# Attention with fp32 split into two parts: where the probabilities are transposed, which PSUM bank takes the third value tile, and who computes the mean squares

## The chip, the cores and the metric

The kernel runs on 1 core of one Trainium2 chip, as one launch. The metric is the device time of that launch in microseconds (us); before the change it is 1468.19 us, the median of 3 runs (1468.01 to 1470.72).

## The reference

A cross-attention layer and a mixture-of-experts layer, both with layer norm ahead and the input added behind. The host does no arithmetic. Cut to what matters here:

```python
x = x + xattn(layernorm(x), ctx, mask)      # x (16, 112, 512), ctx (16, 375, 512), mask (1, 112, 375)
x = x + ffn(layernorm(x))                   # 8 experts, one for each token, and a shared expert
def xattn(h, c, mask):                      # 16 query heads of 128, 4 key/value heads
    q = rmsnorm(split(h @ Wq + bq), qn_w); k = rmsnorm(split(c @ Wk + bk), kn_w); v = split(c @ Wv + bv)
    p = softmax(q @ k.T / sqrt(128) + mask, axis=-1)   # one key head for 4 query heads
    return merge(p @ v) @ Wo
```

## The kernel before

Each fp32 operand of a large product is split into a "high" part (rounded by ScalarE on copying) and a "low" part (the rest, a subtraction on VectorE), and a product is three matmuls (`products`, lines 289 to 291): high times high, high times low, low times high. All order on each engine is written out by hand, with semaphores between the engines; every engine works its own list in order. SP issues nearly all DMAs.

**The query stage** (0 to about 247 us) walks 56 units: 14 tiles of 128 tokens by 4 groups of 4 heads. For unit u, TensorE projects (`project_q`, 12 matmuls of 512 columns), VectorE adds the bias (`q_bias`), ScalarE squares and sums (`q_square`), VectorE turns the sums into mean squares (`q_meansq`, line 1317), GpSimd raises them to the power -0.5 (`q_root`, line 1082), VectorE scales (`q_scale`), TensorE transposes (`turn_q`, in the next unit but one's step), and ScalarE and VectorE split the result (`qT_high`, `qT_low`), which goes to DRAM. Between these stand the layer norm and transposition of the next tiles of x (`ln_measure` and `ln_apply` in steps u % 8 of 2 to 5, `turn_x` and the split of the result in steps u % 8 = 6 and 7), the splits of Wq (`wq_high`, `wq_low`: groups 1, 2, 3 in units 0, 2, 4; stage buffers of 1 MB), of Wk and Wv, of the first context, and the first batch's keys (K_UNITS) and values (V_UNITS).

**The attention stage** (247 to about 937 us) walks 64 slots: 16 batches b by 4 key heads g, s = 4 b + g. In slot s TensorE computes the scores of 4 query heads (`score`, banks `score_ps` 0 and 1 in turn; head h waits for `masked` of head h - 2), between them pieces of the projections of the next batch's keys and values (`fill`: `project_k`, `project_v`), the transposition of the last key tile (`turn_k`), the product of probabilities and values of the slot before (`pv`), another piece of projection, and last the transposition of this slot's own probabilities (`turn_p`, line 1589). VectorE adds the mask and takes the maximum (`highest`, line 1395), negates it (`negate`, for the head before), and makes the low parts of the transposed probabilities (`low_p`, line 1458) ahead of each of the first three heads; then it normalises the exponentials (`weigh`, in two halves), and does the low parts of keys and values, the key bias, the mean squares of the keys (`k_meansq`, line 1333), and low parts of the next context. ScalarE copies the high parts of the probabilities (`high_p`), takes the exponentials (line 1212), then `v_high` or `kT_high`, the key squares (`k_square`), the output (`out_of`, which waits for `pv`) and the high part of a context tile. GpSimd does `k_norm`: power, then a multiplication of 125 x 512 (line 1089). In slots 5 to 20 ScalarE and VectorE also split Wo (`wo_hi`, `wo_lo`; line 1443), one piece a slot.

A batch has three key tiles and three value tiles of 125 rows. All key tiles go through PSUM bank `k_ps`, all value tiles through `v_ps`: value tile 0 is projected in slots g = 0 and 1, tile 1 in g = 2 and in the first fill of g = 3, tile 2 in the second and third fills of g = 3. A value tile may start when the low part of the one before has been read out of the bank. `probs` is one buffer of 112 x 4 x 375.

In the last batch the fills are the output projection of the first token tiles (`project`, banks `k_ps`, `v_ps`, `score_ps`), whose left operand is loaded back from DRAM and split (`at_high`, `at_low`). The routing and expert stages behind (937 us to the end) are untouched by the change.

The lines that carry the order of the slot on TensorE:

```python
def slot(b, g, s):
    score(b, g, s, (0, 1)); fill(b, g, 0); score(b, g, s, (2, 3)); fill(b, g, 1)
    if g > 0 and b < B - 1: turn_k(b + 1, g - 1, s)
    if s > 0: pv(s - 1)
    fill(b, g, 2)
    turn_p(b, g, s)
```

## Time and profile before

| | us |
|---|---|
| median of 3 runs (lowest, highest) | 1468.19 (1468.01, 1470.72) |
| the profiled execution | 1465.6 |
| its span, first to last instruction | 1463.9 |
| TensorE busy | 1358.2 (93%) |
| VectorE busy | 1004.6 (69%) |
| ScalarE busy | 811.1 (55%) |
| GpSimd busy | 269.3 (18%) |
| mean granted TensorE clock | 0.982 |

The profiled execution lies 2.6 us under the median of the runs. Busy shares are of the span. An engine with a high share need not be the one that sets the time of a stage: the waits of TensorE inside a stage say what it lacked. A matmul is pipelined, so the time from one start to the next is what it costs, not its duration. "Stage" below always means a stretch of the span in us.

### The profile page before, as it was taken

Reading aid. Unit: us, or ns where it says so; the run is one execution under the profiler, and the core shown is the slowest. Engines: PE = TensorE matmul, PEld = TensorE weight load, DVE = VectorE, ACT = ScalarE, POOL = GpSimd, SP = SyncE. Lnnn points to the kernel's source line nnn. Section 1 sums busy time; section 2 is a strip of 40 time slices with the busy share of each in tenths; the row PEclk is TensorE's granted clock in tenths of the full one; section 3 lists DMA queues with packets and bytes.
Section 4 is the critical chain, followed back from the end, with each engine's and each line's share of the span. In section 5 each row is a group of like instructions: output and inputs, shape, how many; then the busy total and the mean of one; then the engine's idle time right before and its main releaser. Section 6 shows DMA issues by size and latency. Waiting matters only on the chain. (4 is left out here: it accounts for less than half of the span.)

```text
span 1463.9 us, 21971 instructions
## 1 busy us (share of the span) xinstructions
PE 1358.2 (93%) x6791; PEld 1123.0 (77%) x6791; DVE 1004.6 (69%) x2643; ACT 811.1 (55%) x2259; POOL 269.3 (18%) x276
## 2 busy tenths in 40 slices
PE   5889999999989999999999999989999998999995
PEld 4677777878777788888888888778887886777773
DVE  5788766777777777777777776544435333899994
ACT  4565545666656666666666665322212112799994
POOL 1233332111111111111111120000000111133333
PEclk9999999999999999999999999999999998999998
DMA  5746644557332232323333234354426226774331
GB/s 190 231 146 193 190 137 129 160 149 191 71 88 78 79 97 79 97 62 93 87 88 97 79 80 123 101 196 129 130 80 238 88 87 216 224 229 129 79 77 29
DMA packets 245661, 184.59 MB, mean 126 GB/s; under 512 B 110903, under 2 KB 207787, under 8 KB 245546
## 3 DMA queue, kind: packets, MB, share of 16 engines
q1 hardware_dynamic: 232234, 155.80, 36.0%
q0 software_dynamic: 5824, 12.97, 3.8%
q10 hardware_dynamic: 7488, 14.43, 2.9%
q8 instruction: 55, 0.90, 0.3%
q14 instruction: 60, 0.49, 0.1%
HBM read 118.65 MB, written 66.35 MB: 126 GB/s over the span
## 5 line engine op out<-in xcount | busy, mean ns | idle before, releaser
L1212 ACT ACTIVATE probs<-probs,small 112x375 f32<-112x375 f32 x256 | 154.1, 603 | 146.9 <-DVE small L1400 146.9
L409 DVE TENSOR_TENSOR chunk_lo<-expert_sb,chunk_hi 128x512 fp32r<-128x512 f32 x252 | 160.4, 686 | 16.6 <-ACT chunk_hi L404 15.8
L404 ACT CAST chunk_hi<-expert_sb 128x512 fp32r x252 | 146.4, 620 | 29.6 <-PE o_ps L291 10.7
L1087 POOL TENSOR_TENSOR small<-small,minus_half 125x4 f32<-125x4 f32 x48 | 48.6, 1012 | 520.7 <-DVE small L1333 520.7
L1395 DVE CUSTOM_DVE_ANT_0 probs<-score_ps,mask_sb 112x375 f32<-112x375 f32 x256 | 137.4, 538 | 9.0 <-PE score_ps L291 9.0
L289 PE MATMUL score_ps<-kT_hi,qT_hi 128*112 128x376 f32 x256 | 95.2, 372 | 14.7 <-DVE small L1395 12.9
L289 PE MATMUL v_ps<-wv_hi,ctx_hi 128*125 128x512 f32 x192 | 80.0, 416 | 21.3 <-DVE v_lo L1344 21.3
L1408 DVE TENSOR_SCALAR probs<-probs,small 112x375 f32<-112x375 f32 x256 | 94.8, 413 | 4.5
L1157 ACT ACTIVATE k_squares<-k_sb 125x128 bf16<-125x128 f32 x192 | 57.0, 298 | 73.0 <-DVE k_sb L1328 73.0
L1458 DVE TENSOR_TENSOR pT_lo<-pT_ps,pT_hi 125x448 fp32r<-125x448 f32 x128 | 79.0, 618 | 19.5 <-ACT pT_hi L1243 19.5
L291 PE MATMUL score_ps<-kT_hi,qT_lo 128*112 128x376 f32 x256 | 86.0, 336 | 0.0
L290 PE MATMUL score_ps<-kT_lo,qT_hi 128*112 128x376 f32 x256 | 86.0, 336 | 0.0
L1082 POOL TENSOR_TENSOR small<-small,minus_half 128x4 f32<-128x4 f32 x56 | 58.4, 1043 | 125.6 <-DVE small L1317 125.3
L1147 ACT ACTIVATE q_squares<-q_sb 128x128 bf16<-128x128 f32 x224 | 66.1, 297 | 27.6 <-DVE q_sb L1305 27.5
L289 PE MATMUL score_ps<-wq_hi,at_hi 128*128 128x512 f32 x192 | 78.7, 410 | 0.0
L291 PE MATMUL v_ps<-wv_hi,ctx_lo 128*125 128x512 f32 x192 | 76.8, 400 | 0.0
L290 PE MATMUL v_ps<-wv_lo,ctx_hi 128*125 128x512 f32 x192 | 76.7, 400 | 0.0
L1589 PE MATMUL pT_ps<-ident,probs 112*125 112x112 f32 x512 | 76.1, 271 | 0.1
L289 PE MATMUL k_ps<-wk_hi,ctx_hi 128*125 128x512 f32 x192 | 76.1, 396 | 0.0
L290 PE MATMUL k_ps<-wk_lo,ctx_hi 128*125 128x512 f32 x192 | 76.0, 396 | 0.0
L291 PE MATMUL score_ps<-wq_hi,at_lo 128*128 128x512 f32 x192 | 76.0, 396 | 0.0
L291 PE MATMUL k_ps<-wk_hi,ctx_lo 128*125 128x512 f32 x192 | 76.0, 396 | 0.0
(230 smaller groups left out, 3830.2 us busy)
## 6 DMA issues: line engine op xcount, KB each, us to landing
q_hi<-qo_hi SPq DMA_DIRECT2D x56, 256.0 KB, 2.3
q_lo<-qo_lo SPq DMA_DIRECT2D x56, 256.0 KB, 2.8
qT_hi<-q_hi SPq DMA_DIRECT2D x64, 224.0 KB, 3.5
qT_lo<-q_lo SPq DMA_DIRECT2D x64, 224.0 KB, 3.5
attended<-o_sb SPq DMA_DIRECT2D x64, 224.0 KB, 2.4
at_raw<-attended SPq DMA_DIRECT2D x14, 1024.0 KB, 5.5
ctx_raw<-ctxT SPq DMA_DIRECT2D x16, 750.0 KB, 4.7
xs_rows<-zeros SPq DMA_DIRECT2D x4, 1344.0 KB, 7.6
```

Of the source, the lines that this page charges most:

```text
L289: nc.tensor.matmul(out, a[0], b[0], start=start, stop=False)
L290: nc.tensor.matmul(out, a[0], b[1], start=False, stop=False)
L291: return nc.tensor.matmul(out, a[1], b[0], start=False, stop=stop)
L404: nc.scalar.copy(chunk_part[k % RING][0][:], chunk_of(held, k)).then_inc(chunk_hi, 1)
L409: nc.vector.tensor_tensor(chunk_part[k % RING][1][:], chunk_of(held, k), chunk_part[k % RING][0][:].bitcast(F32), ALU.subtract).then_inc(c ...
L1082: nc.gpsimd.tensor_tensor(q_rs, q_ms, minus_half[:], ALU.pow).then_inc(q_rsqrt, 1)
L1147: last = nc.scalar.activation(q_squares[:, at], q_sb[u % 3][:, at], ACT.Square, accum_out=q_ss[:, h:h + 1])
L1212: nc.scalar.activation(probs[:, h, :], probs[:, h, :], ACT.Exp, bias=neg_top[:, h:h + 1], accum_out=total[:, h:h + 1]).then_inc(exped, 1)
L1395: nc.vector.tensor_tensor_reduce(probs[:, h, :], score_ps[h % 2][0:S, 0:SE], mask_sb[:], 1.0, LOWEST, ALU.add, ALU.max, top[:, h:h + 1]).t ...
L1408: nc.vector.tensor_scalar(probs[:, h, :], probs[:, h, :], inv_total[:, h:h + 1], None, ALU.mult).then_inc(p_normed, 1)
L1458: nc.vector.tensor_tensor(pT_part[1][:, t, :], pT_bank[t][0:TK, 0:G * S], pT_part[0][:, t, :].bitcast(F32), ALU.subtract).then_inc(pT_lo, 1)
L1589: last = nc.tensor.transpose(pT_bank[t][0:TK, h * S:(h + 1) * S], probs[:, h, t * TK:(t + 1) * TK], ident[0:S, 0:S])
```

## The change

Six edits, in one:

1. `probs` becomes two buffers, taken by slots in turn (the second lies over `q_sb`, so slot 1 waits until all queries are transposed). `turn_p` of slot s - 1 stands in slot s, behind the scores of heads 0 and 1, no more at the end of its own slot; it waits for all four heads at once. On VectorE the three `low_p` stand together, behind heads 0 and 1, and each `negate` stands right behind its own `highest`.
2. Value tile 2 goes through `k_ps` (`v_bank`): it waits for the third key tile's bias and no more for value tile 1's low part; in return key tile 0 of the next batch waits for value tile 2's low part. `v_high(b, 2)` becomes the first step of ScalarE in slot g = 0, `v_low(b, 2)` stands behind `highest` of head 0 there.
3. The mean squares of queries and keys are computed on GpSimd, ahead of the power; VectorE's steps for it go.
4. The Wq splits: group 1 ahead of the loop, groups 2 and 3 in units 1 and 3 (before: units 0, 2, 4); SP loads group 2 ahead of x tiles 2 and 3, and the bias has a semaphore for each group.
5. `turn_x` and the split behind it go from steps u % 8 = 6 and 7 to 4 and 6.
6. The first batch's value tiles 1 and 2 are projected behind the unit loop, each ahead of one of the last two `turn_q`; the context tiles of batch 1 that follow them move along.

The diff, cut to its core:

```diff
-K_UNITS, V_UNITS = (46, 48, 50), (51, 53, 55)
+K_UNITS, V_AT = (46, 48, 50), 53
...
-        probs = a_sb("probs", [S, G, SE])
+        probs_even = a_sb("probs0", [S, G, SE])
...
+        with ExitStack() as brief:
+            probs = [probs_even, sb("probs1", [S, G, SE], F32, brief)]
...
+        v_bank = (v_ps, v_ps, k_ps)
...
-        wide_loaded, bq_loaded = [sem(f"wide_loaded{c}") for c in range(KC)], [sem(f"bq_loaded{i}") for i in range(2)]
+        wide_loaded, bq_loaded = [sem(f"wide_loaded{c}") for c in range(KC)], [sem(f"bq_loaded{i}") for i in range(NKV)]
...
+                pe.wait_ge(v_lo, KT * B)
...
             def load_bq(g):
-                sp.dma_start(bq_sb[:, q_cols(g)], bq_rows[0:1, q_cols(g)].broadcast_to([128, G * HD])).then_inc(bq_loaded[min(g, 1)], 16)
+                sp.dma_start(bq_sb[:, q_cols(g)], bq_rows[0:1, q_cols(g)].broadcast_to([128, G * HD])).then_inc(bq_loaded[g], 16)
...
+            sp.wait_ge(w_lo, KC)
+            load_wq(2)
...
-            load_bq(3)
-            sp.wait_ge(w_lo, KC)
-            load_wq(2)
...
+            load_bq(3)
...
             for u in range(UNITS + 2):
...
             def q_root(u):
+                pool.wait_ge(q_squared, u + 1)
+                wait(pool, q_rsqrt, u)
+                nc.gpsimd.tensor_scalar(q_ms, q_ss, 1.0 / HD, RMS_EPS, ALU.mult, ALU.add).then_inc(q_mean, 1)
...
             def k_norm(b, t):
...
+                pool.wait_ge(k_squared, n)
+                wait(pool, k_rsqrt, n - 1)
+                nc.gpsimd.tensor_scalar(k_ms, k_ss, 1.0 / HD, RMS_EPS, ALU.mult, ALU.add).then_inc(k_mean, 1)
...
             def v_high(b, t):
...
-                nc.scalar.copy(v_part[b % 2][0][:, t, :], v_ps[0:TK, :]).then_inc(v_hi, 1)
+                nc.scalar.copy(v_part[b % 2][0][:, t, :], v_bank[t][0:TK, :]).then_inc(v_hi, 1)
...
+            wq_high(1)
...
             for u in range(UNITS + 2):
...
-                if u in (0, 2, 4):
-                    wq_high(u // 2 + 1)
+                if u in (1, 3):
+                    wq_high(u // 2 + 2)
...
-                if u % 8 in (6, 7) and u < UNITS - 8:
-                    xT_high(2 * (u // 8 + 1) + u % 8 - 6)
+                if u % 8 in (4, 6) and u < UNITS - 8:
+                    xT_high(2 * (u // 8 + 1) + u % 8 // 2 - 2)
...
-                if u in V_UNITS:
-                    v_high(0, V_UNITS.index(u))
-                if u - 1 in V_UNITS[:2]:
-                    ctx_high(1, V_UNITS.index(u - 1))
+                if u == V_AT:
+                    v_high(0, 0)
+                if u == UNITS:
+                    v_high(0, 1)
+                    ctx_high(1, 0)
...
             def slot(b, g, s):
...
+                if g == 0:
+                    v_high(b, 2)
...
-                    nc.scalar.activation(probs[:, h, :], probs[:, h, :], ACT.Exp, bias=neg_top[:, h:h + 1],
+                    nc.scalar.activation(probs[s % 2][0:S, h, :], probs[s % 2][0:S, h, :], ACT.Exp, bias=neg_top[:, h:h + 1],
...
-                if g == 0 and 0 < b:
-                    v_high(b, 2)
...
+                if s == 0:
+                    ctx_high(1, 1)
...
             def q_bias(u):
...
-                if u in (0, 2):
-                    dve.wait_ge(bq_loaded[u // 2], (16, 48)[u // 2])
+                if u in (0, 2, 4, 6):
+                    dve.wait_ge(bq_loaded[u // 2], 16)
...
-            def q_meansq(u):
-                dve.wait_ge(q_squared, u + 1)
-                wait(dve, q_rsqrt, u)
-                nc.vector.tensor_scalar(q_ms, q_ss, 1.0 / HD, RMS_EPS, ALU.mult, ALU.add).then_inc(q_mean, 1)
...
-            def k_meansq(b, t):
-                n = KT * b + t
-                dve.wait_ge(k_squared, n + 1)
-                nc.vector.tensor_scalar(k_ms, k_ss, 1.0 / HD, RMS_EPS, ALU.mult, ALU.add).then_inc(k_mean, 1)
...
             def v_low(b, t):
...
-                nc.vector.tensor_tensor(v_part[b % 2][1][:, t, :], v_ps[0:TK, :], v_part[b % 2][0][:, t, :].bitcast(F32),
+                nc.vector.tensor_tensor(v_part[b % 2][1][:, t, :], v_bank[t][0:TK, :], v_part[b % 2][0][:, t, :].bitcast(F32),
...
+            wq_low(1)
             for u in range(UNITS + 2):
...
-                if u in K_UNITS:
-                    k_meansq(0, K_UNITS.index(u))
...
-                if u < UNITS:
-                    q_meansq(u)
-                if u in (0, 2, 4):
-                    wq_low(u // 2 + 1)
+                if u in (1, 3):
+                    wq_low(u // 2 + 2)
...
-                if u % 8 in (6, 7) and u < UNITS - 8:
-                    xT_low(2 * (u // 8 + 1) + u % 8 - 6)
+                if u % 8 in (4, 6) and u < UNITS - 8:
+                    xT_low(2 * (u // 8 + 1) + u % 8 // 2 - 2)
...
-                if u in V_UNITS:
-                    v_low(0, V_UNITS.index(u))
-                if u - 1 in V_UNITS[:2]:
-                    ctx_low(1, V_UNITS.index(u - 1))
+                if u == V_AT:
+                    v_low(0, 0)
+                if u == UNITS:
+                    v_low(0, 1)
+                    ctx_low(1, 0)
...
             def highest(s, h):
...
-                nc.vector.tensor_tensor_reduce(probs[:, h, :], score_ps[h % 2][0:S, 0:SE], mask_sb[:], 1.0, LOWEST,
+                nc.vector.tensor_tensor_reduce(probs[s % 2][0:S, h, :], score_ps[h % 2][0:S, 0:SE], mask_sb[:], 1.0, LOWEST,
...
                 for h in (2 * half, 2 * half + 1):
-                    nc.vector.tensor_scalar(probs[:, h, :], probs[:, h, :], inv_total[:, h:h + 1], None, ALU.mult).then_inc(p_normed, 1)
+                    nc.vector.tensor_scalar(probs[s % 2][0:S, h, :], probs[s % 2][0:S, h, :], inv_total[:, h:h + 1], None, ALU.mult).then_inc(p_normed, 1)
...
             def slot(b, g, s):
...
-                for h in range(G):
-                    if h < KT and s > 0:
-                        low_p(s - 1, h)
+                if s == 1:
+                    dve.wait_ge(q_turned, UNITS)
+                for h in (0, 1):
...
-                    if h > 0:
-                        negate(s, h - 1)
+                    if h == 0 and g == 0:
+                        v_low(b, 2)
+                    negate(s, h)
+                if s > 0:
+                    for t in range(KT):
+                        low_p(s - 1, t)
+                for h in (2, 3):
+                    highest(s, h)
...
-                negate(s, G - 1)
+                    negate(s, h)
...
-                if g == 0 and 0 < b:
-                    v_low(b, 2)
...
-                if g < KT and ahead:
-                    k_meansq(b + 1, g)
...
+                if s == 0:
+                    ctx_low(1, 1)
...
+                    if t == 0:
+                        wait(pe, v_lo, n)
...
             def project_v(b, t, chunks):
...
-                    wait(pe, v_lo, n)
+                    if t == 2:
+                        pe.wait_ge(k_biased, n + 1)
+                    else:
+                        wait(pe, v_lo, n - t)
+                        if t == 1:
+                            pe.wait_ge(v_lo, n)
...
-                    last = products(pe, v_ps[0:TK, :], [a[:, c, t * TK:(t + 1) * TK] for a in ctx_part],
+                    last = products(pe, v_bank[t][0:TK, :], [a[:, c, t * TK:(t + 1) * TK] for a in ctx_part],
...
-                if u % 8 in (6, 7) and u < UNITS - 8:
-                    turn_x(2 * (u // 8 + 1) + u % 8 - 6)
+                if u % 8 in (4, 6) and u < UNITS - 8:
+                    turn_x(2 * (u // 8 + 1) + u % 8 // 2 - 2)
...
-                if u in V_UNITS:
-                    project_v(0, V_UNITS.index(u), range(KC))
-            for u in range(UNITS - 2, UNITS):
-                turn_q(u)
+                if u == V_AT:
+                    project_v(0, 0, range(KC))
+            for t in (1, 2):
+                project_v(0, t, range(KC))
+                turn_q(UNITS - 3 + t)
...
-            def turn_p(b, g, s):
-                for heads in (range(G // 2), range(G // 2, G)):
-                    pe.wait_ge(p_normed, 4 * s + heads.stop)
-                    for t in range(KT):
-                        if 0 in heads:
-                            wait(pe, pT_lo, KT * (s - 1) + t + 1)
-                            if t == 2 and g > 0 and b < B - 1:
-                                pe.wait_ge(kT_lo, KT * (b + 1) + g)
-                        for h in heads:
-                            last = nc.tensor.transpose(pT_bank[t][0:TK, h * S:(h + 1) * S], probs[:, h, t * TK:(t + 1) * TK], ident[0:S, 0:S])
-                        if G - 1 in heads:
-                            last.then_inc(p_turned, 1)
+            def turn_p(s):
+                b, g = s // NKV, s % NKV
+                pe.wait_ge(p_normed, 4 * s + 4)
+                for t in range(KT):
+                    wait(pe, pT_lo, KT * (s - 1) + t + 1)
+                    if t == 2 and g > 0 and b < B - 1:
+                        pe.wait_ge(kT_lo, KT * (b + 1) + g)
+                    for h in range(G):
+                        last = nc.tensor.transpose(pT_bank[t][0:TK, h * S:(h + 1) * S], probs[s % 2][0:S, h, t * TK:(t + 1) * TK], ident[0:S, 0:S])
+                    last.then_inc(p_turned, 1)
...
             def slot(b, g, s):
...
+                if s > 0:
+                    turn_p(s - 1)
...
-                turn_p(b, g, s)
...
             def tail():
+                turn_p(4 * B - 1)
...
```

## Rows read from the trace of the kernel before

**Rows 1.** Windows: span, busy PE PEld DVE ACT POOL, clock, DMA share, GB/s

```profile
10.90:51.60 40.70, 31.31 (x131) 24.82 (x129) 25.99 (x60) 18.45 (x67) 8.13 (x9) 0.92 0.63 202
...
307.90:492.40 184.50, 166.52 (x867) 138.63 (x866) 141.73 (x412) 113.89 (x341) 26.35 (x25) 0.98 0.41 108
```

**Rows 2.** Waits of TensorE: waited for, us in total, times, longest us

```profile
PE v_ps L289 <- DVE v_lo L1344: 21.3, 29, 1.2
PE score_ps L289 <- DVE small L1395: 12.9, 26, 1.0
PE o_ps L289 <- DVE wq_lo L1285: 9.4, 3, 3.6
PE score_ps L1498 <- DVE q_sb L1311: 8.3, 8, 1.7
...
PE turn_ps L1480 <- DVE xT_lo L1275: 5.7, 5, 2.6
```

**Rows 3.** Timeline of TensorE, slots 32 to 36: start, duration, instruction, idle before

```profile
596.34 0.40 PE L289 MATMUL score_ps<-kT_hi,qT_hi 128*112 128x376 f32 x1
...
604.99 0.59 PE L1589 MATMUL pT_ps<-ident,probs 112*125 112x112 f32 x4
...
606.22 0.41 PE L289 MATMUL score_ps<-kT_hi,qT_hi 128*112 128x376 f32 x1
...
616.01 0.41 PE L289 MATMUL score_ps<-kT_hi,qT_hi 128*112 128x376 f32 x1
...
626.02 0.41 PE L289 MATMUL score_ps<-kT_hi,qT_hi 128*112 128x376 f32 x1
...
631.15 0.50 PE L289 MATMUL v_ps<-wv_hi,ctx_hi 128*125 128x512 f32 x1 [1.23 <-DVE v_lo L1344]
...
637.56 0.41 PE L289 MATMUL score_ps<-kT_hi,qT_hi 128*112 128x376 f32 x1
```

**Rows 4.** Timeline of VectorE, slots 33 and 35

```profile
606.99 0.62 DVE L1458 TENSOR_TENSOR pT_lo<-pT_ps,pT_hi 125x448 fp32r<-125x448 f32 x1
...
617.00 0.61 DVE L1458 TENSOR_TENSOR pT_lo<-pT_ps,pT_hi 125x448 fp32r<-125x448 f32 x1
...
631.02 0.54 DVE L1395 CUSTOM_DVE_ANT_0 probs<-score_ps,mask_sb 112x375 f32<-112x375 f32 x1
...
631.67 0.15 DVE L1405 RECIPROCAL small<-small 112x2 f32<-112x2 f32 x1
```

**Rows 5.** Timeline of ScalarE, slot 33: the step behind the last exponential

```profile
612.02 0.66 ACT L1168 ACTIVATE kT_hi<-turn_ps,kw_sb 128x500 fp32r<-128x500 f32 x1
```

**Rows 6.** Timeline of VectorE, slots 6 and 7, with pieces of Wo

```profile
310.11 0.61 DVE L1458 TENSOR_TENSOR pT_lo<-pT_ps,pT_hi 125x448 fp32r<-125x448 f32 x1
...
321.58 0.61 DVE L1458 TENSOR_TENSOR pT_lo<-pT_ps,pT_hi 125x448 fp32r<-125x448 f32 x1
```

**Rows 7.** Tile wq_lo: duration of a piece of Wo's low part, ns min/median/max

```profile
L1443 DVE TENSOR_TENSOR wq_lo<-wide_raw,wq_hi x16: 684/1428/1531, 308.9 to 481.9; 128x512 fp32r<-128x512 f32 x16
```

**Rows 8.** Timeline of GpSimd and VectorE: key multiplication and first piece of Wo

```profile
308.60 1.04 POOL L1089 TENSOR_TENSOR k_sb<-k_sb,small 125x512 f32<-125x512 f32 x1
...
308.86 1.33 DVE L1443 TENSOR_TENSOR wq_lo<-wide_raw,wq_hi 128x512 fp32r<-128x512 f32 x1
```

**Rows 9.** Windows, slot 7: the granted clock (the number behind GpSimd's)

```profile
325.00:332.00 7.00, 6.29 (x24) 5.28 (x25) 3.66 (x12) 3.25 (x9) 0.00 (x0) 0.76 0.37 96
```

**Rows 10.** Timeline of TensorE: unit 2, and the end of the query stage

```profile
22.23 0.76 PE L289 MATMUL o_ps<-wq_hi,xT_hi 128*128 128x512 f32 x1 [3.56 <-DVE wq_lo L1285]
...
245.01 0.66 PE L1498 MATMUL score_ps<-ident,q_sb 128*128 128x128 f32 x4 [1.75 <-DVE q_sb L1311]
...
247.43 0.62 PE L289 MATMUL score_ps<-kT_hi,qT_hi 128*112 128x376 f32 x1 [1.77 <-DVE qo_lo L1321]
```

**Rows 11.** Groups of GpSimd: its one small tensor-scalar; busy us, mean ns

```profile
L507 POOL TENSOR_SCALAR token_i<-block_in 128x1 int32<-128x1 f32 x21 | 8.1, 385 | 21.3 <-DMA block_in<-xs_rows 20.0
```

**Rows 12.** Timeline of ScalarE, end of slot 59

```profile
883.27 1.91 ACT L326 CAST at_hi<-at_raw 128x2048 fp32r<-128x2048 f32 x1 [0.78 <-DMA at_raw<-attended]
```

## What the change will do: the prediction

> **What bounds the kernel now.** I read the page first, then the windows by stage, the waits of TensorE, and the timelines of TensorE and VectorE through one batch. TensorE is the most loaded engine, but the windows show two stretches where it is well under its span: 31.3 of 40.7 us in the first units of the query stage, at a granted clock of 0.92, and 166.5 of 184.5 us in slots 6 to 21, where the pieces of Wo are split [rows 1]. The waits of TensorE name what it lacks [rows 2]: the low part of a value tile (21.3 us, 29 times, at most 1.2), a free score bank (12.9 us, 26 times), Wq's low parts (9.4 us, 3 times), scaled queries (8.3 us) and the split of x (5.7 us). The timeline of one batch shows the price in place [rows 3]: slot 33 (g = 1) has no wait and takes 606.22 to 616.01, 9.79 us; slot 34 takes 10.01; slot 35 (g = 3), with the same number of matmuls, takes 11.54 because value tile 2 waits 1.23 us for tile 1's low part; slot 32 (g = 0) takes 9.88. A wait thus costs more than its idle time: 11.54 - 9.79 = 1.75 us for 1.23.
>
> Beside TensorE runs a second loop, VectorE and ScalarE handing work to each other. From slot 33's first `low_p` to slot 34's it is 617.00 - 606.99 = 10.01 us [rows 4]: longer than TensorE's 9.79, so it already sets slot 34. In the slots with a piece of Wo it is 321.58 - 310.11 = 11.47 us [rows 6], and there it is the bound in three slots of four.
>
> **The change, part by part.** The sum is against the profiled execution (1465.6 us, span 1463.9), which lies 2.6 us under the median of the runs.
>
> *Value tile 2 in the key bank.* Its wait goes, since the third key tile's bias was added a slot earlier. What is late next in slot g = 3 is nothing on TensorE up to 9.8 us, the length of slot 33. There are 10 such slots outside the Wo stretch, 1.75 each, and slot 59 with about 1.2: 18.7 us. The short wait in g = 0 (29 waits are 15 of 1.23 and 14 of about 0.2 [rows 2]) goes with `v_low(b, 2)` moved to the head of the slot: 10 slots at 0.2 to 0.5, I take 0.4, 4 us. The new wait that comes for it: the next batch's first key tile, 2.3 us into the slot (two scores about 1.0, and `turn_p` 606.22 - 604.99 = 1.23 [rows 3]), needs that low part. Behind the first `highest` it should end 2.0 to 2.1 us into the slot. Cover is 0.2 us; without it the wait returns at 0 to 0.5 us a batch.
>
> *`turn_p` one slot later, from a second buffer.* No wait of TensorE for normalised probabilities stands in rows 2, so the move by itself removes no idle time. It costs no matmul (the same 12 transpositions). What it does is to change the VectorE-ScalarE loop. Before, the exponentials came behind three `low_p` and two `highest`, and from the first `low_p` to the end of the last exponential it was 612.02 - 606.99 = 5.03 us [rows 4, 5]. Now VectorE does two `highest` with their own `negate`, three `low_p`, and two more. A `highest` with a `negate` that waits for it is 631.67 - 631.02 = 0.65 us [rows 4]; a `low_p` about 0.54; so the last head is negated 4.3 us on and its exponential done at 4.9. The loop becomes 10.01 - 0.1 = 9.9 us against TensorE's 9.8. But VectorE may now run up to 3 us behind the slot's start before TensorE feels it (head 3's scores come 4.2 us into the slot and need head 1's maximum), and slots g = 3 (no key bias, no key squares) and g = 0 (no `kT_low`) give it back. So outside the Wo stretch I take TensorE's own time: 0.2 us in each of 11 slots g = 2, 2.2 us. `pv` now stands 1.2 us later in its slot, and behind it on ScalarE `out_of`, the copy of a value or context tile, and the exponentials. In g = 1 and 2 the key squares end about 10.0 us into the slot and `pv` at 8.5, so 1.5 us of cover remains. The mean squares' waits go from VectorE as well, but they stood beside this same chain (ScalarE's `out_of` and copy ran meanwhile), so I give nothing for them.
>
> Sum outside the Wo stretch: 18.7 + 4 + 2.2 = 24.9 us; bounds 18 (half the g = 0 and g = 2 share, new waits of 0.4 in ten batches) to 27.
>
> *Slots with Wo.* Four batches' worth took 184.5 us, 46.1 each. TensorE alone would take 3 x 9.8 + 9.4 = 38.8. The new loop: g = 1 and 2 by 0.1 shorter, 11.15 and 11.37 [rows 6]; g = 0 without `kT_low`, 10.7; g = 3 without the key steps and with an unblocked piece of Wo, 9.1: together 42.3 us. That is 3.8 a batch, 15 us. About 3 of it is clock: in slot 7, behind a 1.2 us wait, the granted clock is 0.76 over 7 us [rows 9], half speed for part of it, and slot 15 is as long (14.5 us against 13.0 of slots 11 and 19). The waits that remain (about 1 us in g = 0, 1.5 in g = 3) can drop it again. Bounds: 7 us (only the value waits and their restart, 4 x 1.75) to 24 (below).
>
> *Pieces of Wo and GpSimd.* A piece takes 0.68 us at least, 1.43 at the median [rows 7]; the long ones lie over the key multiplication, which starts at 308.60 just before the piece at 308.86 [rows 8]. With the mean squares on GpSimd the multiplication comes 0.33 to 0.55 us behind the squares in place of 0.37 plus the same power, by bounds of 0.2 to 0.4 for the new instruction (mean of the nearest row 0.385 us [rows 11], which writes integers). So it still starts first, by 0.1 us at the tight end. The Trainium skill, page SBUF - State Buffer, section Who interferes with whom, has an exclusive lock between a VectorE instruction with two SBUF inputs and a GpSimd instruction that reads SBUF: the one that starts first blocks the other wholly. By this rule, and the trace agrees (1.33 against 0.68), a small delay of the multiplication would turn the order round; that is a rival below.
>
> *The start.* Group 1 of Wq is split ahead of the loop. It delays the first bias by about 2 us, which TensorE doesn't feel (unit 1 covers it). The wait of 3.56 us at unit 2 [rows 10] goes, as do most of the other two of rows 2's 9.4, and the half clock behind two of them (about 1.3 each). Loads: group 2's load passes two x loads on SP's queue; those have until unit 2's layer norm, over 10 us. What is late next: with no gap left, units 2 to 7 wait for scaled queries behind the 2.3 us low parts of Wq, and `turn_x` in steps 4 and 6 for the layer norm just ahead of it, 0.6 to 1.4 us each, by hand 6 us in all. Net gain 6 us, bounds 2 to 11.
>
> *`turn_x` and mean squares in the other units.* Of the 5.7 us for the split of x [rows 2] I take 2.6 off (two waits of 1.3), of the scaled-query waits 1; but GpSimd has the mean squares behind the layer norm's root where that stands first in its list, 14 units by 0.2 to 0.4, of which TensorE feels about a quarter: +1. Net 2.5, bounds -1 to 5.
>
> *The end of the query stage.* The 1.75 us wait at 245.01 is now filled with a value projection; the one at 247.43 (1.77) stays, since the first scores still wait for the last query's low part [rows 10]. With one gap instead of two the first scores run at full clock, about 1.4 us. The first slot's key projection now waits about 1 us for `v_low`. Net 2.5, bounds 0 to 5.
>
> *The last batch.* `at_high` waits for its load [rows 12], whose issue on SP stands behind `out_of`, now later in the slot while the slots are shorter; and `project` into `k_ps` now also waits for the last value low part. Slot 60 longer by 2, slot 63 shorter by 1: +1, bounds -1 to +4.
>
> Sum: 24.9 + 15 + 6 + 2.5 + 2.5 - 1 = 49.9 us. 1465.6 - 50 = 1415.6 for the profiled execution; on the median of the runs, 1468.2 - 50 = 1418.
>
> **The rivals.** (a) *The lock turns round*: the pieces of Wo start before the key multiplication. 12 pieces lose 0.75 us: 9 us more, 1409. For it: a margin of 0.1 us; against: the multiplication is already queued when the context's low part ends. Chance 0.12. (b) *The Wo slots keep their loop*: waits for the key bank in g = 0 and dropped clocks eat the 0.1, and only 7 of 15 us come: 1426. For it: rows 6 and 9. Chance 0.17. (c) *The start gives nothing*: loads and the queries' scaling are the bound there, DMA being busy for 63% of that stage [rows 1]: 6 to 8 us less, 1425. Chance 0.12. (d) *Slower*: ScalarE's list closes through `pv`. If `out_of` becomes the last thing ahead of the value or context copy, each slot's loop grows by the 1.23 us that `pv` was moved, to 11.1 us: a batch would take 44.5 in place of 41.2, +3.3 in 10.7 batches, +1 in the four Wo batches, less 11 of the query stage: 1468 + 35 + 4 - 10 = 1497. It decides once `pv` ends over 1.5 us later than I put it. Against it: in rows 4 and 5 the key path, not `pv`, leads to the low part. Chance 0.04. (e) *The change doesn't do what it says*: the new wait of the key bank takes the place of the old one of the value bank and all else is hidden, 1467. Chance 0.02.
>
> **How the numbers follow.** Forecast 0.53, (a) 0.12, (b) 0.17, (c) 0.12, (d) 0.04, (e) 0.02. A measurement of this kernel can tell about 0.2% (3 us) from no change. Faster: all but (d) and (e), 0.94; same 0.02; slower 0.04. The range: the forecast's own bounds, terms not all at one end, 1408 to 1429; with (a), (b) and (c) and their mixtures 1405 to 1436.
>
> **What would show it.** No wait of value matmuls for `v_lo` in TensorE's waits, and slots g = 3 of 9.8 us; four slots outside the Wo stretch of 38.8 to 39.0 us. In the Wo stretch 42 us for four slots, `highest` of head 0 starting 2 to 4 us into the slot, pieces of Wo still at 1.3 to 1.5 us (0.68 is rival a). Unit 8 at about 45.5 us in place of 51.6. The routing and expert stages as long as before. Wrong if matmuls of `k_ps` in g = 0 wait for `v_lo` over 0.5 us, if ScalarE's `out_of` waits for `pv` and the copy behind it is what VectorE waits for, or if slot 60 exceeds 17 us.

## The result, and the profile after

The changed kernel takes 1425.67 us (median of 4 runs, 1424.52 to 1426.32) against 1468.1 us for the kernel before on the same chip: a ratio of 0.9709, 95% interval 0.9692 to 0.9726. The forecast was 1418, 1405 to 1436: the sign and the range held, the gain was 42.4 us in place of 50. The profiled execution has a span of 1422.8 us at a mean granted clock of 0.984 (before: 1463.9 and 0.982), so its gain is 41.1 us.

Where it went is read from TensorE's timeline, by the starts of units and slots in both traces:

| stretch | before | after | gain | forecast |
|---|---|---|---|---|
| start to unit 8 | 51.6 | 46.8 | 4.8 | 6 |
| units 8 to 45 | 142.2 | 143.1 | -0.9 | 2.5 |
| unit 46 to slot 0's end | 62.9 | 59.9 | 3.0 | 2.5 |
| slots 1 to 5 and 22 to 59 | 443.0 | 419.6 | 23.4 | 24.9 |
| slots 6 to 21 (Wo) | 184.5 | 170.7 | 13.8 | 15 |
| slot 60 to the first router matmul | 60.7 | 63.8 | -3.1 | -1 |
| the rest | 518.9 | 518.8 | 0.1 | 0 |

The waits of TensorE after (same columns as [rows 2]):

```profile
PE turn_ps L1486 <- DVE x_sb L1284: 12.0, 10, 6.5
PE score_ps L1504 <- DVE q_sb L1325: 9.3, 10, 2.3
PE k_ps L292 <- DVE v_lo L1348: 8.1, 6, 4.8
PE score_ps L292 <- DVE small L1397: 7.3, 7, 1.2
...
PE turn_ps L1486 <- DVE xT_lo L1289: 2.6, 1, 2.6
```

Against [rows 2]: the 21.3 us of `v_ps` for `v_lo` are gone, as are the 9.4 us for Wq's low parts. In their place stand 8.1 us of the key bank for `v_lo`, and more than half of that is one wait of 4.8 us; the others are one of 0.98 in slot 0 and four of 0.6 in slots 8, 12, 16 and 20. New too: nine waits for the layer norm's output behind the start (the 6.5 us one is the start itself, and was there before).

Windows of the kernel after (span, busy PE PEld DVE ACT POOL, clock, DMA share, GB/s): the start, the Wo stretch, slots 22 to 59, slots 60 to 62.

```profile
10.90:46.80 35.90, 29.43 (x131) 22.10 (x129) 25.15 (x53) 19.09 (x68) 9.48 (x16) 1.00 0.65 205
...
299.60:470.30 170.70, 160.99 (x865) 137.16 (x864) 142.79 (x398) 115.38 (x336) 28.04 (x36) 1.00 0.44 117
470.34:840.13 369.79, 369.79 (x2055) 329.20 (x2054) 296.95 (x913) 256.87 (x774) 68.85 (x94) 1.00 0.34 93
840.13:879.60 39.47, 34.27 (x172) 30.00 (x171) 24.58 (x70) 19.62 (x40) 0.50 (x1) 0.96 0.38 106
```

The same window for slots 22 to 59 of the kernel before:

```profile
492.40:884.28 391.88, 377.82 (x2057) 326.22 (x2056) 290.91 (x939) 251.12 (x766) 64.35 (x65) 1.00 0.32 89
```

From slot 22 to slot 60 TensorE is busy for the whole 369.79 us: nothing is left there but its own work. In the Wo stretch 9.7 us are open, and the clock of 0.98 [rows 1] has become 1.00. The slots themselves, TensorE's timeline after, first scores of slots 33 to 37 (compare [rows 3]):

```profile
577.68 0.33 PE L292 MATMUL score_ps<-kT_hi,qT_hi 128*112 128x376 f32 x1
...
587.49 0.34 PE L292 MATMUL score_ps<-kT_hi,qT_hi 128*112 128x376 f32 x1
...
597.31 0.33 PE L292 MATMUL score_ps<-kT_hi,qT_hi 128*112 128x376 f32 x1
...
607.12 0.33 PE L292 MATMUL score_ps<-kT_hi,qT_hi 128*112 128x376 f32 x1
...
616.49 0.33 PE L292 MATMUL score_ps<-kT_hi,qT_hi 128*112 128x376 f32 x1
```

Slots g = 1, 2, 3 and 0 take 9.81, 9.82, 9.81 and 9.37 us, 38.8 together, where [rows 3] has 9.79, 10.01, 11.54 and, for g = 0, 9.88.

### The profile page after: what moved, and what is told of

Its sections match the earlier page's. It is cut to its first block and busy times, and to the rows that moved or that the text cites. A ratio compares the mean times of both kernels' runs of the same rounds, so it can differ in the third digit from the quotient of the medians.

```text
span 1422.8 us, 22033 instructions
## 1 busy us (share of the span) xinstructions
PE 1345.3 (95%) x6791; PEld 1124.1 (79%) x6791; DVE 1005.2 (71%) x2539; ACT 819.7 (58%) x2259; POOL 286.2 (20%) x380
## 5 line engine op out<-in xcount | busy, mean ns | idle before, releaser
L408 ACT CAST chunk_hi<-expert_sb 128x512 fp32r x252 | 146.0, 620 | 29.2 <-PE o_ps L294 10.4
L1397 DVE CUSTOM_DVE_ANT_0 probs<-score_ps,mask_sb 112x375 f32<-112x375 f32 x256 | 139.4, 545 | 18.8 <-PE score_ps L294 17.7
L1095 POOL TENSOR_SCALAR small<-small 125x4 f32<-125x4 f32 x48 | 9.3, 193 | 475.7 <-ACT k_squares L1167 475.5
L292 PE MATMUL score_ps<-kT_hi,qT_hi 128*112 128x376 f32 x256 | 87.9, 343 | 9.1 <-DVE small L1397 7.3
L1257 ACT CAST pT_hi<-pT_ps 125x448 fp32r<-125x448 f32 x128 | 61.9, 533 | 39.5 <-PE pT_ps L1602 39.4
L292 PE MATMUL k_ps<-wk_hi,ctx_hi 128*125 128x512 f32 x192 | 79.5, 414 | 3.5 <-DVE v_lo L1348 3.4
L292 PE MATMUL score_ps<-wq_hi,at_hi 128*128 128x512 f32 x192 | 78.9, 411 | 0.0
L1157 ACT ACTIVATE q_squares<-q_sb 128x128 bf16<-128x128 f32 x224 | 66.2, 298 | 20.9 <-DVE q_sb L1319 16.8
L293 PE MATMUL score_ps<-wq_lo,at_hi 128*128 128x512 f32 x192 | 76.1, 396 | 0.0
L1173 ACT ACTIVATE qo_hi<-score_ps,qws 128x512 fp32r<-128x512 f32 x56 | 38.5, 687 | 64.6 <-PE score_ps L1504 47.0
L1464 DVE TENSOR_TENSOR pT_lo<-pT_ps,pT_hi 125x448 fp32r<-125x448 f32 x128 | 73.3, 615 | 3.2 <-ACT pT_hi L1257 3.2
L292 PE MATMUL score_ps<-chunk_hi,eT_hi 128*128 128x512 f32 x168 | 71.3, 424 | 4.1 <-DVE chunk_lo L413 2.7
L292 PE MATMUL o_ps<-pT_hi,v_hi 125*128 125x448 f32 x192 | 74.0, 386 | 0.0
```

The costliest lines, as they stand in the source:

```text
L292: nc.tensor.matmul(out, a[0], b[0], start=start, stop=False)
L293: nc.tensor.matmul(out, a[0], b[1], start=False, stop=False)
L408: nc.scalar.copy(chunk_part[k % RING][0][:], chunk_of(held, k)).then_inc(chunk_hi, 1)
L1157: last = nc.scalar.activation(q_squares[:, at], q_sb[u % 3][:, at], ACT.Square, accum_out=q_ss[:, h:h + 1])
L1257: nc.scalar.copy(pT_part[0][:, t, :], pT_bank[t][0:TK, 0:G * S]).then_inc(pT_hi, 1)
L1397: nc.vector.tensor_tensor_reduce(probs[s % 2][0:S, h, :], score_ps[h % 2][0:S, 0:SE], mask_sb[:], 1.0, LOWEST, ALU.add, ALU.max, top[:, h: ...
```

## The experiments

A run is read in two ways: by its ratio to the kernel before, timed beside it on the same chip, and by stretches of its trace, which tell small things apart. First score means the start of slot 0.

| kernel | unit 8 | units 8 to 45 | first score | slots 6 to 21 | 22 to 59 | slot 60 | ratio (95%) |
|---|---|---|---|---|---|---|---|
| before | 51.6 | 142.2 | 247.4 | 184.5 | 391.9 | 14.6 | 1 |
| changed | 46.8 | 143.1 | 242.3 | 170.7 | 369.8 | 17.3 | 0.9709 (0.9692 to 0.9726) |
| e1_root | 43.8 | 139.5 | 235.7 | 170.7 | 369.8 | 16.5 | 0.9670 (0.9645 to 0.9694) |
| e2_turnx | 46.1 | 146.0 | 245.0 | 170.7 | 369.8 | 16.8 | 0.9727 (0.9705 to 0.9749) |
| e3_means | 45.9 | 144.2 | 242.3 | 170.3 | 369.8 | 17.4 | 0.9722 (0.9700 to 0.9744) |
| e4_wq | 51.6 | 145.2 | 249.2 | 170.7 | 369.8 | 16.8 | 0.9756 (0.9732 to 0.9781) |
| e5_turnp | 46.9 | 143.4 | 242.7 | 175.0 | 384.0 | 17.5 | 0.9870 (0.9849 to 0.9891) |
| e6_vbank | 45.4 | 142.9 | 244.8 | 183.9 | 387.6 | 16.1 | 0.9959 (0.9944 to 0.9974) |
| e7_both | 45.6 | 143.0 | 241.5 | 170.4 | 369.7 | 17.3 | 0.9713 (0.9696 to 0.9730) |
| e8_wo | 45.6 | 143.1 | 241.1 | 160.4 | 369.3 | 17.0 | 0.9640 (0.9620 to 0.9660) |
| e9_last_load | 45.5 | 144.7 | 242.5 | 170.7 | 369.8 | 11.8 | 0.9695 (0.9673 to 0.9718) |
| e10_bank_alone | 53.8 | 141.7 | 249.1 | 174.7 | 383.7 | 17.7 | 0.9899 (0.9882 to 0.9917) |
| b1_three | 44.0 | 139.6 | 236.0 | 160.4 | 369.3 | 11.8 | 0.9563 (0.9540 to 0.9585) |
| b2_five | 43.9 | 137.2 | 232.3 | 160.5 | 369.3 | 11.8 | 0.9542 (0.9518 to 0.9565) |

The table shows its own scatter: the changed kernel, e5, e8 and e9 have the same query stage, and their first scores lie between 241.1 and 242.7, their units 8 to 45 between 143.1 and 144.7. Each stretch comes from one execution of its kernel. e6_vbank's first score is later because the first batch's value tile 2, too, waits for its bank again (2.26 us). Where an edit doesn't touch them, the two slot columns repeat within 0.5 us and slot 60 within 1 us.

### The value bank and the order of the slot

**Both parts undone in turn, then the bank alone.** e5_turnp undoes the order, e6_vbank the bank:

```diff
                 score(b, g, s, (0, 1))
-                if s > 0:
-                    turn_p(s - 1)
...
                 fill(b, g, 2)
+                turn_p(s)
```

```diff
-        v_bank = (v_ps, v_ps, k_ps)
+        v_bank = (v_ps, v_ps, v_ps)
```

> The changed kernel with the transposition of the probabilities back at the end of its own slot on TensorE, and VectorE's old order (a low part ahead of each of the first three maxima, each negation one head late); two buffers and all else as changed. My forecast priced this move at 0.2 us in 11 slots outside the Wo stretch and 0.1 us a slot within it: the time from slot 22 to slot 60 grows by 2 to 4 us (369.8 now), slots 6 to 21 by 1 to 2 us (170.7 now). Rival L (with the value bank free, the loop of VectorE and ScalarE of 10.0 us is what binds all slots): 38.83 us for four slots becomes 40.0, 10 to 13 us more from slot 22 to 60, 4 to 8 more in slots 6 to 21, and a wait of the key bank for v_lo of 0.5 us or more in each batch.

> The changed kernel with all value tiles through v_ps again (tile 2 waits for tile 1's low part, the key bank no more for tile 2's). The forecast's largest term, 1.75 us a batch: slot 22 to slot 60 longer by 16 to 19 us, slots 6 to 21 by 4 to 8 us, the total 20 to 27 us more, slots g = 3 at 11.5 us. Rival L (the gain comes from the other order of the slot, in which the low part of tile 1 is ready earlier against its matmul): slots g = 3 stay below 10.5 us and the total is less than 8 us longer.

Undoing the order added 14.2 us from slot 22 to 60 (my forecast's term: 2 to 4), undoing the bank 17.8 us. For the order, Theory L comes nearest (it had 10 to 13, and the key bank does wait 0.98 us in each batch); for the bank my forecast's term is right in size, and its rival is refuted. The wait behind it is another than in the kernel before: with the new order the value matmuls of slots g = 3 wait 1.5 to 2.1 us for the low part (0.9 in slot 59), in place of 1.23. In slots 6 to 21 undoing the bank cost 13.2 us where 4 to 8 were expected (slots g = 3 take 15.2 to 16.3 us there, their matmuls in part at a lower clock, see the last section), and the whole kernel 35 us (span 1458.0) in place of 20 to 27. But 14.2 and 17.8 make 32.0, and the two kernels before and after are only 22.1 apart there. So each undone part takes with it something that the other gives. The direct test is the kernel before with the bank alone:

> The kernel before with the third value tile in the key bank alone (its high part first in ScalarE's slot g = 0, its low part behind the first maximum on VectorE), the place of the transposition and VectorE's order as before. My forecast's term for this edit alone, 1.75 us in each slot g = 3 and 0.4 in each g = 0: slot 22 to slot 60 takes 391.9 - 22 = 369 to 373 us. Theory O (undoing the order took 14.2 us and undoing the bank 17.8 us of a gain of 22.1, so they overlap: the bank frees TensorE, but VectorE's loop then binds at 10.0 us a slot, and the key bank's new wait of 0.97 us comes): 382 to 386 us, slots g = 2 and 3 at 10.0 us and g = 0 at 10.6. Slots 6 to 21: 174 to 181 in place of 184.5.

383.7 us, against 369 to 373 by my forecast's terms and 382 to 386 by Theory O. TensorE's timeline of that kernel, first scores of slots 34 to 37, and the new wait of the key bank in slot 36:

```profile
604.83 0.41 PE L290 MATMUL score_ps<-kT_hi,qT_hi 128*112 128x376 f32 x1
...
614.81 0.41 PE L290 MATMUL score_ps<-kT_hi,qT_hi 128*112 128x376 f32 x1
...
624.88 0.41 PE L290 MATMUL score_ps<-kT_hi,qT_hi 128*112 128x376 f32 x1
...
627.12 0.47 PE L290 MATMUL k_ps<-wk_hi,ctx_hi 128*125 128x512 f32 x1 [0.98 <-DVE v_lo L1346]
...
635.48 0.41 PE L290 MATMUL score_ps<-kT_hi,qT_hi 128*112 128x376 f32 x1
```

Slot g = 3 falls from 11.54 to 10.07 us, not to 9.8: with the bank free, VectorE's loop of 10.0 [rows 4] is the next bound, as the equal length suggests. And g = 0 grows from 9.88 to 10.60, because the key projection now waits 0.98 us for tile 2's low part. This is VectorE in the run with the order undone, at the head of slot 36 (the slot begins at 619.02):

```profile
619.41 0.62 DVE L1462 TENSOR_TENSOR pT_lo<-pT_ps,pT_hi 125x448 fp32r<-125x448 f32 x1 [0.72 <-ACT pT_hi L1257]
619.95 0.55 DVE L1397 CUSTOM_DVE_ANT_0 probs<-score_ps,mask_sb 112x375 f32<-112x375 f32 x1
620.42 0.08 DVE L1397 DVE_READ_ACCUMULATOR2_ANT small<- 112x1 f32 x1
620.42 0.69 DVE L1348 TENSOR_TENSOR v_lo<-k_ps,v_hi 125x512 fp32r<-125x512 f32 x1
```

The value low part starts 1.40 us into the slot; in the changed kernel it starts hardly earlier, 1.33 us (608.45 against 607.12). But with the old order TensorE wants it 1.27 us in (621.26 less the wait of 0.97), since no transposition stands between the scores and the key projection. So in g = 0 what the new order gives is the 1.2 us of transposition that cover the new wait. How much of e5's other losses comes from TensorE's order and how much from VectorE's was not tried apart.

The gain over the kernel before in slots 22 to 59, by the kind of slot. The forecast's row has its prices (0.4 in g = 0, 0.2 in g = 2, 1.75 in g = 3, 1.2 in slot 59) times the slots of this stretch:

| | nine g = 0 | nine g = 1 | ten g = 2 | ten g = 3 | sum |
|---|---|---|---|---|---|
| forecast for the whole change | 3.6 | 0 | 2.0 | 17.0 | 22.6 |
| changed kernel | 4.1 | 0.1 | 1.8 | 16.1 | 22.1 |
| bank alone (e10_bank_alone) | -6.4 | 0.0 | -0.1 | 14.7 | 8.2 |
| all but the bank (e6_vbank) | 4.5 | 0.1 | 1.7 | -2.1 | 4.3 |

All but the bank stands for the order: the mean squares do nothing in this stretch, by e3_means. It keeps the new places of `v_high(b, 2)` and `v_low(b, 2)`, as e10_bank_alone has them too. What both edits give in g = 0 comes only where the order is new, what they give in g = 3 only where the bank is.

In slots 6 to 21 the bank alone gives 9.9 of the 13.8 us (184.54 to 174.67), all but the bank 0.7 (e6_vbank: 183.85).

### The pieces of Wo beside GpSimd

**e8_wo** takes each low piece of Wo out of VectorE's list end and puts it one slot later, behind the low parts of the probabilities:

```diff
                         low_p(s - 1, t)
+                if WO_AT < s <= WO_AT + NH:
+                    h = s - WO_AT - 1
...
-                if WO_AT <= s < WO_AT + NH:
-                    h = s - WO_AT
```

> The changed kernel with each low piece of Wo one slot later on VectorE, behind the three low parts of the probabilities, where GpSimd multiplies no keys. Theory K (the pieces beside the key multiplication set the loop of the Wo slots): the 11 or 12 pieces of 1.47 us become 0.68 us, and slots 6 to 21 are shorter by 5 to 9 us than 170.7. Rival S (what binds there is ScalarE's list, its piece of Wo and what stands ahead of it, VectorE has 1.5 us of idle time ahead of the context's low part): the pieces become 0.68 us too, but slots 6 to 21 are shorter by less than 3 us. The other stretches as they are.

10.3 us less in slots 6 to 21: Theory K, and more than its 9. In the changed kernel, GpSimd and then VectorE at the end of slot 6's list:

```profile
312.85 1.19 POOL L1099 TENSOR_TENSOR k_sb<-k_sb,small 125x512 f32<-125x512 f32 x1
```

```profile
312.46 0.68 DVE L1311 TENSOR_TENSOR ctx_lo<-ctx_raw,ctx_hi 128x500 fp32r<-128x500 f32 x1 [1.52 <-ACT ctx_hi L1149]
313.06 1.53 DVE L1449 TENSOR_TENSOR wq_lo<-wide_raw,wq_hi 128x512 fp32r<-128x512 f32 x1
314.51 0.53 DVE L1397 CUSTOM_DVE_ANT_0 probs<-score_ps,mask_sb 112x375 f32<-112x375 f32 x1
```

The tile's line, first of the changed kernel, then of e8_wo (ns min/median/max):

```profile
L1449 DVE TENSOR_TENSOR wq_lo<-wide_raw,wq_hi x16: 683/1467/1532, 301.6 to 461.6; 128x512 fp32r<-128x512 f32 x16
```

```profile
L1430 DVE TENSOR_TENSOR wq_lo<-wide_raw,wq_hi x16: 679/681/686, 304.9 to 455.0; 128x512 fp32r<-128x512 f32 x16
```

The multiplication starts 0.2 us before the piece, and the piece ends 0.55 us behind it (314.59 against 314.04), a little less than its own undisturbed length. Away from it all 16 pieces take 0.68 us; in the changed kernel the four in slots g = 3, at the same place in the list but with no key multiplication beside them, already do. Twelve pieces by 0.79 are 9.5 us. On TensorE the waits that went are seven for a free score bank (7.3 us) and the four of 0.6 us for `v_lo`, 9.7 of the 10.3 us. How much comes from the lock and how much from the step being further from the loop's end was not tried apart. The rule of the Trainium skill that the prediction cites (page SBUF - State Buffer, section Who interferes with whom: the one that starts first blocks the other) holds in these rows.

### The query stage

**e1_root** turns one order on GpSimd round:

```diff
+                q_root(u)
                 if u % 8 in (2, 4) and u < UNITS - 8:
                     ln_root(2 * (u // 8 + 1) + u % 8 // 4)
-                q_root(u)
```

> The changed kernel, with one order on GpSimd turned round: in the query stage the mean squares and the power of a unit stand ahead of the layer norm's root, no more behind it. Theory R (my forecast priced this order at 0.2 to 0.4 us in 14 units, a quarter of it felt, and that was too little): in the trace of the changed kernel the mean square of unit 2 begins 1.9 us after its squares, because the root of the layer norm stands ahead and waits for VectorE. The waits for q_sb at 32.49, 42.04, 61.87, 95.52, 103.67 and 125.27 us (1.23, 1.22, 2.27, 0.60, 0.33, 0.81 us) fall or go, and the first score starts 4 to 8 us before 242.34; the whole time falls by as much, about 1420. Rival T (turn_x stands too near to the layer norm): the waits of turn_ps for x_sb take their place, and the first score moves by less than 2 us. Later stages the same by both.

The first score comes 6.7 us earlier. GpSimd in unit 2, changed kernel and then e1_root:

```profile
29.59 0.56 POOL L1081 TENSOR_TENSOR small<-small,minus_half 128x1 f32<-128x1 f32 x1 [5.55 <-DVE small L1280]
30.23 0.19 POOL L1086 TENSOR_SCALAR small<-small 128x4 f32<-128x4 f32 x1
30.51 1.01 POOL L1089 TENSOR_TENSOR small<-small,minus_half 128x4 f32<-128x4 f32 x1
```

```profile
26.58 0.19 POOL L1086 TENSOR_SCALAR small<-small 128x4 f32<-128x4 f32 x1 [4.49 <-ACT q_squares L1157]
26.85 1.01 POOL L1089 TENSOR_TENSOR small<-small,minus_half 128x4 f32<-128x4 f32 x1
27.83 0.56 POOL L1081 TENSOR_TENSOR small<-small,minus_half 128x1 f32<-128x1 f32 x1
```

In the changed kernel the squares of unit 2 end at 28.3 us, but the mean square waits for a root that itself waits for VectorE's statistics (29.51), and starts at 30.23. With the order turned it follows the squares at once. The change did not bring this order in, however. GpSimd in unit 2 of the kernel before:

```profile
30.06 0.56 POOL L1077 TENSOR_TENSOR small<-small,minus_half 128x1 f32<-128x1 f32 x1 [4.76 <-DVE small L1266]
30.58 1.01 POOL L1082 TENSOR_TENSOR small<-small,minus_half 128x4 f32<-128x4 f32 x1
```

There the power stands behind the same root, and VectorE's list has the mean square behind the layer norm's statistics. So the 6.7 us are what the new place of the mean squares makes possible, not what the change lost. The first rival, that the waits for `x_sb` take the gain, is refuted, though five of them stay.

**e2_turnx, e3_means, e7_both** undo the place of `turn_x`, the mean squares, and both:

```diff
-                if u % 8 in (4, 6) and u < UNITS - 8:
-                    turn_x(2 * (u // 8 + 1) + u % 8 // 2 - 2)
+                if u % 8 in (6, 7) and u < UNITS - 8:
+                    turn_x(2 * (u // 8 + 1) + u % 8 - 6)
```

```diff
-                nc.gpsimd.tensor_scalar(q_ms, q_ss, 1.0 / HD, RMS_EPS, ALU.mult, ALU.add).then_inc(q_mean, 1)
...
+                if u < UNITS:
+                    q_meansq(u)
```

> The changed kernel with turn_x and the split behind it back in steps u % 8 = 6 and 7 on TensorE, ScalarE and VectorE; all else as changed. Theory T: TensorE's waits for x_sb behind the start (nine waits of 0.4 to 2.0 us, 5.5 us in all) go and the waits of the second transposition for xT_lo (two of 1.3 and two of 0.3 us in the kernel before) come back: the first score 2 to 4 us before 242.34. Rival R (the layer norm's root on GpSimd is what TensorE feels): within 1.5 us of 242.34, the wait for q_sb staying where it is. My forecast's own term (moving turn_x gains 2.6 us): the first score 2 to 3 us later than 242.34.

> The changed kernel with the mean squares of queries and keys back on VectorE, in the places they had before the change. Theory R: in the query stage VectorE gives the mean squares ahead of GpSimd's wait for the root only if it comes to them early; they stand behind the layer norm's steps there, so about half of the gain of the reordered root: the first score 2 to 4 us earlier. Attention stage outside the Wo stretch: 38.8 us per batch as now, since VectorE's loop there has cover (by the forecast, which gave nothing for them). Rival M (the mean squares off VectorE are what frees its loop): a batch of four slots becomes 39.5 to 40.5 us in place of 38.83, 8 to 18 us in all, and the Wo stretch is 3 to 6 us longer than 170.7.

> The changed kernel with both turn_x back in steps 6 and 7 and the mean squares back on VectorE. Alone the first put the first score from 242.34 to 244.95 us, the second left it at 242.34. If the two are independent: 244.9 to 245.2. If they hang together (Theory I: mean squares on GpSimd behind the layer norm's root cost 1.5 us a time in the units in which turn_x formerly stood clear of it, so that the early turn_x only repairs what GpSimd's order spoils): 240 to 243 us, and the query edits 3 and 5 together gain nothing over the kernel before. The rest of the span as in the run with the mean squares alone on VectorE.

e2_turnx: 2.6 us later, against my Theory T and as the forecast's own term had it. e3_means: no change at the first score, against Theory R, and none from slot 22 on, as R had it and against Rival M. e7_both: 241.5, near the 241.1 to 242.7 of kernels with the query stage as changed. Read by the first score alone, the early `turn_x` is worth 2.6 us with the mean squares on GpSimd and nothing without them, which is Theory I. The waits say otherwise. TensorE in units 8 to 45 (us):

| kernel | `turn_x` | mean squares | waits for x_sb | for q_sb | for xT_lo | TensorE busy | stretch |
|---|---|---|---|---|---|---|---|
| before | late | VectorE | 0 | 6.6 | 3.1 | 132.4 | 142.2 |
| e7_both | late | VectorE | 0 | 7.4 | 3.1 | 132.3 | 143.0 |
| e2_turnx | late | GpSimd | 0 | 9.7 | 2.4 | 133.8 | 146.0 |
| e3_means | early | VectorE | 4.6 | 3.3 | 0 | 136.1 | 144.2 |
| changed | early | GpSimd | 4.6 | 4.0 | 0 | 134.4 | 143.1 |

The early `turn_x` takes 2.6 us of waiting away with the mean squares on VectorE (10.5 to 7.9) and 3.5 with them on GpSimd (12.1 to 8.6). What undoes this is the busy time, up by 3.8 us in the first pair and by 0.6 in the second: the same matmuls at a lower clock. In the changed kernel it falls behind one wait of 2.27 us, as the window there shows; in the kernel before, whose longest wait in this stretch is 1.4 us, it is 1.00 throughout.

```profile
61.87 0.66 PE L1504 MATMUL score_ps<-ident,q_sb 128*128 128x128 f32 x4 [2.27 <-DVE q_sb L1325]
...
61.80:65.80 4.00, 3.93 (x13) 3.16 (x14) 2.39 (x7) 1.90 (x9) 1.76 (x3) 0.57 0.46 140
```

So Theory I is not shown. Each row is one execution, and the intervals of the four ratios (0.9709 to 0.9727) overlap. Together, edits 3 and 5 gain nothing that can be told.

**e4_wq** puts the old order of the Wq splits back:

```diff
             xT_high(1)
-            wq_high(1)
...
-                if u in (1, 3):
-                    wq_high(u // 2 + 2)
+                if u in (0, 2, 4):
+                    wq_high(u // 2 + 1)
```

> The changed kernel with the old order of the Wq splits and loads (groups 1, 2, 3 in units 0, 2, 4; group 2's load behind x tiles 2 and 3). Forecast's term: worth 6 us at the start, so unit 8 starts at 52 to 53 us in place of 46.8 and the total is 5 to 6 us longer. Rival (what the start gained is lost again by unit 12, since the splits of Wk and Wv and the layer norm bind there): unit 8 at 51 to 52 us but unit 16 at 79 to 81 in place of 78.9, and the total less than 2.5 us longer.

Unit 8 at 51.6, 4.8 us later than in the changed kernel, the first score 6.8 later, and nothing of it is lost by unit 16 (84.0 against 78.9). The forecast's 6 us hold within the scatter, and the prediction's rival (c) and the rival of this run are refuted. The scatter at the start is large, however: in e10_bank_alone, whose start is that of the kernel before, unit 8 begins at 53.8 in place of 51.6.

### The last batch, and two combinations

**e9_last_load** issues the load of the first output rows in slot 58 and takes its high part ahead of the output in slot 59:

```diff
-                if s == 4 * B - 5:
+                if s == 4 * B - 6:
                     sp.wait_ge(k_proj, KT * B)
...
+                if s == 4 * B - 5:
+                    at_high(act, 0)
                 if s > 0:
                     out_of(s - 1)
```

> The changed kernel with the load of the first output rows issued one slot earlier (slot 58, once the last key tile is projected, in place of slot 59 behind the queries' loads; it was issued at 834.07 us and its high part began at 841.94), and that high part ahead of the output in ScalarE's list of slot 59. Theory A (in slot 60 TensorE waits for a chain load, high part, low part 2.2 us, and only then the maximum and tile 2's value low part that the changed kernel puts behind it): the 4.77 us wait becomes 0 to 1.5 us and slot 60 takes 11 to 13 us in place of 17.3; total 5 to 6 us less. Rival V (the new wait of the bank for the value low part is the cause by itself): slot 60 stays above 15.5 us.

Slot 60 takes 11.76 us in place of 17.30, Theory A. TensorE in slot 60, changed and then e9_last_load:

```profile
847.38 0.69 PE L292 MATMUL k_ps<-wq_hi,at_hi 128*128 128x512 f32 x1 [4.77 <-DVE v_lo L1348]
```

```profile
845.89 0.47 PE L292 MATMUL k_ps<-wq_hi,at_hi 128*128 128x512 f32 x1 [0.80 <-DVE v_lo L1348]
```

The wait is named after the value low part in both, but what was late was the step ahead of it on VectorE, as VectorE's timeline of the changed kernel shows:

```profile
843.87 2.29 DVE L333 TENSOR_TENSOR at_lo<-at_raw,at_hi 128x2048 fp32r<-128x2048 f32 x1 [4.18 <-ACT at_hi L329]
846.08 0.54 DVE L1397 CUSTOM_DVE_ANT_0 probs<-score_ps,mask_sb 112x375 f32<-112x375 f32 x1
846.54 0.09 DVE L1397 DVE_READ_ACCUMULATOR2_ANT small<- 112x1 f32 x1
846.54 0.69 DVE L1348 TENSOR_TENSOR v_lo<-k_ps,v_hi 125x512 fp32r<-125x512 f32 x1
```

The total fell by less than the 5.5 us of the slot: 2 us by the ratios, whose intervals overlap. In its trace slots 0 to 5 took 59.6 us against 57.3, which eats 2.3 (see the last section).

**b1_three** joins e1_root, e8_wo and e9_last_load; **b2_five** adds two edits:

```diff
-                if u % 8 in (4, 6) and u < UNITS - 8:
+                if u % 8 in (5, 7) and u < UNITS - 8:
                     turn_x(2 * (u // 8 + 1) + u % 8 // 2 - 2)
...
-            for t in (1, 2):
-                project_v(0, t, range(KC))
-                turn_q(UNITS - 3 + t)
+            project_v(0, 1, range(KC))
+            turn_q(UNITS - 2)
+            project_v(0, 2, range(2))
+            turn_q(UNITS - 1)
+            project_v(0, 2, range(2, KC))
```

> The changed kernel with three edits of this study together: the unit's power ahead of the layer norm's root on GpSimd (alone it put the first score 6.7 us earlier), the low pieces of Wo one slot later (alone 10.3 us off slots 6 to 21), and the earlier load and high part for the last batch. If they are independent (they lie in three different stretches): first score at 235.7, slots 6 to 21 in 160.4, and the total 20 to 23 us under the changed kernel, about 1403. Rival: a faster query stage brings the load of Wo and the first slots into each other, and less than 17 us come.

> The three edits, and two more: turn_x and its split in steps u % 8 = 5 and 7, two steps behind the layer norm's first part, and the last query's transposition between the halves of the third value tile's projection. Theory T2: the waits of turn_ps for x_sb (4 us behind the start in the run with the reordered root, one of 2.1) go, and the 1.77 us wait of the first scores for the last query's low part: the first score 4 to 6 us before that of the three edits, the total about 1398. Rival: with the waits for x_sb gone, the scaled queries are late in the same units (as with turn_x in steps 6 and 7), and only the 1.8 us of the end come.

1402.56 us (1400.04 to 1404.71) and 1399.93 us (1396.4 to 1401.7). The three edits are independent: 236.0, 160.4 and 11.8 in the table are those of the single runs. With the two added ones the first score comes 3.7 us earlier still, just under Theory T2's 4 to 6; whether b2_five beats b1_three by its time can't be told, the intervals overlap. Both beat the kernel before by over 4% and the changed kernel by over 1%.

## Why the prediction was right, and where it was not

*Outside the Wo stretch, 24.9 forecast, 23.4 measured.* For the whole change the terms held as well as the sum: from slot 22 to 59 it gave 4.1, 1.8 and 16.1 us in slots g = 0, 2 and 3, for 3.6, 2.0 and 17.0. So did the cover of 0.2 us for the key bank's new wait: no such wait stands outside slots 0, 8, 12, 16, 20 and 60. As prices of single edits they do not hold. I had put 22.7 us to the bank (18.7 and 4) and written of the order that "the move by itself removes no idle time". The bank alone gives 8.2 us in these slots, and taking the order back costs 14.2. Two steps fail there. "What is late next in slot g = 3 is nothing on TensorE up to 9.8 us" is true only with the new order; with the old one it is 10.0, VectorE's loop, which the same text has as what sets slot 34. And the cover is there only with the new order; without it g = 0 waits 0.98 us and grows by 0.7 us a slot, the larger part of the miss.

*Slots with Wo, 15 forecast, 13.8 measured.* The size held, its account in part. VectorE's loop from slot 12 to 16 of the changed kernel, by the first low part of each slot (the L1464 on pT_ps):

```profile
368.07 1.15 DVE L1464 TENSOR_TENSOR pT_lo<-pT_ps,pT_hi 125x448 fp32r<-125x448 f32 x2
...
378.70 1.15 DVE L1464 TENSOR_TENSOR pT_lo<-pT_ps,pT_hi 125x448 fp32r<-125x448 f32 x2
...
390.13 1.15 DVE L1464 TENSOR_TENSOR pT_lo<-pT_ps,pT_hi 125x448 fp32r<-125x448 f32 x2
...
401.70 1.15 DVE L1464 TENSOR_TENSOR pT_lo<-pT_ps,pT_hi 125x448 fp32r<-125x448 f32 x2
...
410.97 1.15 DVE L1464 TENSOR_TENSOR pT_lo<-pT_ps,pT_hi 125x448 fp32r<-125x448 f32 x2
```

10.63, 11.43, 11.57 and 9.27 us for g = 0 to 3, 42.9 together, where I had 10.7, 11.15, 11.37 and 9.1, together 42.3. The 0.1 us that the new order should take off g = 1 and 2 did not come. I had also named a wait of the key bank in g = 0 of over 0.5 us as a sign of error: four such waits of 0.6 us stand in this stretch. The pieces were still 1.47 us, as forecast, and the 9 us that rival (a) put on their lock measured 10.3 us when the piece was moved.

*The start, 6 forecast, 4.8 measured* (6.8 up to the first score in e4_wq): right within its scatter.

*`turn_x` and mean squares, 2.5 forecast, -0.9 measured.* This is the largest miss, and the sign was wrong. The failed step: "Of the 5.7 us for the split of x ... I take 2.6 off (two waits of 1.3), of the scaled-query waits 1". Both came, and more: in units 8 to 45 the first fell by 3.1 us, the second by 2.6. But I had put at nothing here what comes in their place, `turn_x` waiting for the layer norm just ahead of it, which I had counted for the start only: 4.6 us in seven waits. That leaves 1.1 us less of waiting, and TensorE's busy time rose by 2.1 us, behind the 2.27 us wait. The term for the layer norm's root ("14 units by 0.2 to 0.4, of which TensorE feels about a quarter") is mis-sized too, for it counts the instruction and not what the instruction waits for: in unit 2 the mean square stands 2.0 us behind its squares. It does not explain the miss, as the kernel before had that order and e3_means changes nothing at the first score; but turning it was worth 6.7 us.

*The end of the query stage, 2.5 forecast, 3.0 measured*, of which 1.8 is slot 0, where the clock decides (below). In five of the other runs slot 0 takes 9.05 to 9.07 us in place of 7.51, so the close fit is in part luck.

*The last batch, -1 forecast, -3.1 measured.* Slot 60 took 17.3 us, above the 17 that I had named as a sign of error. The mechanism (load, and the value low part that the projection now waits for) was right; mis-sized was "slot 60 longer by 2": it measured 2.7, and slot 63 with what follows up to the router was not 1 shorter but 0.5 longer.

Of the rivals, (b) forecast 1426 and the time is 1425.67, but that is chance: its waits for the key bank came, yet 13.8 of 15 us of the Wo stretch came too, and the clock there stayed at 1.00. Likewise (c) at 1425. (d) and (e) did not occur; `pv`, 1.2 us later in its slot, is waited for by ScalarE's output nowhere that TensorE feels from slot 22 to 59, where it has no gap at all.

## What to carry to other kernels

When one edit brings a wait that another covers, the gain belongs to neither: price each edit against what is late next without the other, and try each alone before crediting one. A step put behind another on an in-order engine costs that step's wait, not its duration. Where a step is moved to end one wait, look for the wait that it begins at its new place. And a long low-part subtraction with both inputs in SBUF is best put where GpSimd reads nothing.

## What was not expected

The clock in slot 0 is not the same in each execution, though the changed kernel, e8_wo and e9_last_load have the same instructions up to there. Behind the same two gaps (1.76 or 1.77 us, then 0.97 or 0.98) the window over the key projection of the changed kernel, and the like window of e8_wo:

```profile
244.00:248.00 4.00, 3.44 (x17) 2.98 (x18) 2.15 (x9) 1.68 (x5) 0.14 (x2) 1.00 0.22 66
```

```profile
242.80:246.80 4.00, 3.46 (x9) 2.85 (x10) 1.08 (x5) 1.35 (x4) 0.14 (x2) 0.57 0.21 64
```

At a granted clock of 0.57, near the level of 1.2 GHz, slot 0 takes 9.05 us in place of 7.51; in e9_last_load, at 0.50 over the like window, 10.34. So the price of the same gaps differs by up to 2.8 us between single profiles. In e6_vbank, gaps of 1.14 and 2.08 us in slot 7 made it 15.35 us long, where the changed kernel with the first of them alone has 11.6: 3.75 us for 2.08 of waiting. The second of them, and the window from there to the slot's end, at a clock of 0.75:

```profile
323.49 0.79 PE L292 MATMUL v_ps<-wv_hi,ctx_hi 128*125 128x512 f32 x1 [2.08 <-DVE v_lo L1348]
...
323.49:330.10 6.61, 6.61 (x26) 5.51 (x27) 3.00 (x12) 3.21 (x8) 0.00 (x0) 0.75 0.37 96
```
